# Flamingo block, attention of layers 0 to 2: TensorE's row-maximum tiles issued one at a time

### What does this kernel compute?

```python
# layer 0: 16 heads of 16; layer 1: 8 heads of 32; layer 2: 16 heads of 64
scores = jnp.einsum('bhqd,bhkd->bhqk', wq, wk) / jnp.sqrt(DEPTH)   # layer 2: no scale
scores = scores - (1.0 - vm) * NEG - causal                        # layer 0 only
probs = jax.nn.softmax(scores, axis=-1)
out = jnp.einsum('bhqk,bhkd->bhqd', probs, wv)
```

### What does the change do?

```diff
-    PER_TILE = (1, 2, 2, 1)
     PIECES = {1: {2: 0}, 2: {2: 0, 3: 1}, 3: {1: 0, 2: 1, 3: 2}}[taken]
...
+                def maximum_tile(s, n, ahead):
+
+                    if n < ahead:
+                        scores_for_max(pe, s + 1, s, *divmod(n, KC), smax_done, smax_ready)
+                    return n + 1
+
...
                         for j in range(HG):
                             scores(s, kt, j)
+                            next_one = maximum_tile(s, next_one, ahead)
                             if j in PIECES and kt:
                                 values(s, kt - 1, PIECES[j])
...
-
-                            for _ in range(PER_TILE[j]):
-                                if next_one < ahead:
-                                    scores_for_max(pe, s + 1, s, *divmod(next_one, KC), smax_done, smax_ready)
-                                    next_one += 1
+                            if j in PIECES or j == 3:
+                                next_one = maximum_tile(s, next_one, ahead)
                             if kt == TURN_AT and j == 0 and s + 1 in ahead_of:
                                 turn_maxima(pe, s, m_step, mT_ready)
```

### Where does the old version spend its time?

How to read it: one execution, slowest core, us unless ns; L and a number is a source line. 1 busy time by engine, 2 the same in 40 slices (tenths; PEclk the granted TensorE clock), 3 DMA queues, 4 the chain that set the end, 5 groups by cost and what they waited for, 6 DMA issues and landing times. The chain is left out here.

```text
span 5712.2 us, 70461 instructions
## 1 busy us (share of the span) xinstructions
PE 4502.0 (79%) x25718; PEld 1844.8 (32%) x25730; DVE 3736.0 (65%) x6102; ACT 2192.9 (38%) x3298; POOL 1802.8 (32%) x1155
## 2 busy tenths in 40 slices
PE   5887887637999878778999899978965666576775
PEld 2222222313222337322222222234433444344442
DVE  6787887564776130446777677722247998789885
ACT  1666665202466312434555445511112333233331
POOL 1101000020000000005656465510006877677772
PEclk7998998868899989979999899989987777678777
DMA  4111010002100003341020202030041000000000
GB/s 126 25 27 27 11 26 27 0 0 73 25 13 12 17 4 118 110 121 41 20 50 22 45 20 48 19 111 0 0 100 42 8 8 6 9 8 9 6 6 20
DMA packets 198889, 193.98 MB, mean 34 GB/s; under 512 B 66540, under 2 KB 170412, under 8 KB 197930
## 3 DMA queue, kind: packets, MB, share of 16 engines
q1 hardware_dynamic: 198570, 189.77, 12.8%
HBM read 123.53 MB, written 59.89 MB: 32 GB/s over the span
## 5 line engine op out<-in xcount | busy, mean ns | idle before, releaser
L1101 ACT ACTIVATE a2e_st<-ps,fp_cols 128x512 f32<-128x512 f32 (+1 forms) x832 | 546.5, 685 | 554.9 <-PE ps L978 554.7
L778 DVE TENSOR_REDUCE a2mx_part<-ps 128x1 f32<-128x512 f32 x1088 | 581.2, 569 | 238.4 <-PE ps L760 235.7
L2140 ACT ACTIVATE e_heads<-ps 128x1024 f32<-128x1024 f32 (+1 forms) x416 | 403.1, 1021 | 867.6 <-PE ps L2096 867.6
L903 POOL TENSOR_TENSOR a2acc<-a2acc,a2e_st 128x1536 f32<-128x1536 f32 (+1 forms) x176 | 618.8, 3516 | 326.0 <-ACT a2e_st L1101 323.8
L2193 POOL TENSOR_TENSOR sum_a<-e_heads 128x1024 f32<-128x1024 f32 (+1 forms) x208 | 487.4, 2343 | 704.3 <-ACT e_heads L2140 704.2
L2096 PE MATMUL ps<-max_top,neg_identb 128*128 128x512 bf16 (+1 forms) x832 | 297.0, 494 | 354.0 <-DVE max_top L2155 264.0
L2197 POOL TENSOR_TENSOR sum_a<-sum_a 128x512 f32<-128x512 f32 (+5 forms) x624 | 508.8, 815 | 48.9
L786 DVE CUSTOM_DVE_ANT_0 ps<-ps,pad_row 128x512 f32<-128x512 f32 (+1 forms) x816 | 458.6, 604 | 90.0 <-PE ps L760 77.7
L978 PE MATMUL ps<-a2q_st,a2k_st 128*128 128x512 f16 (+3 forms) x1664 | 494.6, 383 | 14.5 <-issue 9.7
L2176 DVE TENSOR_TENSOR e_heads<-e_heads,ps 128x2048 f32<-128x2048 f32 (+1 forms) x208 | 475.7, 2287 | 7.2
L1003 PE MATMUL ps<-a2e_st,a2v_st 128*64 128x512 f32 (+1 forms) x1664 | 449.8, 620 | 0.0
(11 more groups left out here) (362 smaller groups left out, 6831.6 us busy)
## 6 DMA issues: line engine op xcount, KB each, us to landing
w<-in_L_ffn_w SPq DMA_DIRECT2D x16, 1024.0 KB, 7.4
a2q_st<-scr_q SPq DMA_DIRECT2D x54, 256.0 KB, 4.8
a2k_st<-scr_k SPq DMA_DIRECT2D x15, 800.5 KB, 11.0
a2v_st<-scr_v SPq DMA_DIRECT2D x5, 1664.0 KB, 18.6
scr_k<-k_part SPq DMA_DIRECT2D x32, 256.0 KB, 2.4
scr_q<-q_part SPq DMA_DIRECT2D x32, 256.0 KB, 2.4
scr_o<-a2on SPq DMA_DIRECT2D x32, 256.0 KB, 2.2
attended<-scr_o SPq DMA_DIRECT2D x4, 2048.0 KB, 20.3
```

Source lines behind the costliest of these rows:

```text
L778: last = dve.tensor_reduce(to, src, AX.X, ALU.max)
L903: eng.tensor_tensor(a, first, e_st[0:kw, t % E_SLOTS, heads_, :], ALU.add).then_inc(mine, 1)
L1101: last = act.activation(to, src, ACT.Exp, scale=exp_scale[0:kw, :])
```

### How fast was the old version?

| what | before |
|---|---|
| time, median of 3 runs | 5709.89 us (5704.1 to 5716.18) |
| profiled execution: time / span | 5713.96 us / 5712.2 us |
| layer 0, 130 to 950 us: PE busy / DVE busy / granted clock | 707.72 us / 689.86 us / 0.93 |
| layer 1, 1440 to 1830 us: the same | 377.30 us / 285.70 us / 0.96 |
| layer 2, 2550 to 3720 us: the same | 1093.62 us / 823.51 us / 0.97 |
| VectorE's maximum of one tile, mean: layer 0 (L786, 512 keys for most) / layers 1 and 2 (L778, both sizes) | 604 ns / 569 ns |
| PE idle before the maximum tiles (L760) with VectorE's maximum as the releaser: a0 / a1 / a2 | 37.9 us / 4.6 us / 45.1 us |
| PE idle before the transpose (L768) in layer 0, until VectorE's last part (L813) | 49.9 us, 17 times |

### Did it help?

Run time went down by 1.1%.

The changed kernel takes 5642.73 us (median of four, 5639.3 to 5653.01) against 5709.1 us before (5704.1 to 5716.18): a ratio of 0.9886, 95% interval 0.9869 to 0.9903, so 66 us less. The profiled execution, the slowest of the four, took 5653.01 us with a span of 5651.2 us.

What follows compares the result with a forecast made beforehand. The prediction took TensorE to set the pace in layer 2 and VectorE in layer 0. Gains of 50 + 33 + 5 = 88 us gave 5622 us, range 5582 to 5672.

Steps and rivals of the forecast that it cites:

- Layer 2, 50 us forecast: In layer 2, a pair's second tile waits until VectorE empties a bank; 50 of 67 us counted as won.
- The discount to 50 us: In layer 2, about 0.39 us lost per key tile, 67 us in all, of which 50 us counted as won.
- Layer 1, 5 us forecast: Layer 1 has three banks and waits only 4.6 us; 5 us counted as won.
- Layer 0, 33 us forecast: In layer 0, VectorE runs dry for 0.54 us behind a value product; 33 us counted as won.
- A maximum tile issued ahead of the value product keeps a third bank full through it: In layer 0, the step said to keep VectorE supplied through the value product; 33 us counted as won.
- the some 92 short waits that the prediction counted: In layer 0, VectorE's waits of 0.5 us left after taking one long wait off each of 16 steps; 46 us.
- The way to a loss: In some 420 key tiles, TensorE held ahead of the value product, 0.25 us each, costs 105 us; chance of slower 0.06.

### Why was the prediction right in its total, and wrong about layer 0?

The main cause: in layer 2 TensorE hardly waits any more for VectorE to empty one of the two banks of the maximum tiles. From the first to the last transpose of its maxima that layer fell from 1150.3 to 1087.6 us, by 62.7 us where the medians differ by 66, and the waits for a bank listed in that stretch fell from 31.0 us to 0.3. With VectorE's maxima cut from 512 to 65 columns, and nothing moved on TensorE, the same stretch took 1078.3 us in the old order and 1076.1 us in the new one: the order costs next to nothing where the bank is free in time.

- **Layer 2, 50 us forecast, 62.7 us measured.** The prediction read a loss of 0.30 us from each pair of wide tiles and 0.48 us from each narrow and wide pair, 67 us in all; short maxima in the old order took away 72.0 us, so the sum of the waits was sized well. The discount to 50 us was too large. A maximum tile and the scores behind it take TensorE 0.65 us, and three wide maxima in a row take VectorE 1.94 us, 0.65 us each: the two engines fit. With the new order kept, cutting the maxima to 65 columns took off another 11.5 us, so at most that much waiting is left. TensorE's drawn busy time hid part of the wait: it fell by 23 us, from 1082.9 to 1059.4 us, though the work is the same.
- **Layer 1, 5 us forecast, 7.4 us measured** (368.1 to 360.7 us). The size came near by luck. The prediction took it from the 4.6 us that TensorE is listed as waiting for a bank, and these lie among the first step's maxima, which the change leaves alone; they are still 4.6 us after it. What the trace shows in the steps that were won is a wide tile held behind a narrow one: from the narrow tile to the scores behind the pair 0.52 us passed where 0.26 would do, too short a wait to be listed, and with scores between the two tiles the wide one starts 0.25 us after these scores. No run tested this by itself.
- **Layer 0, 33 us forecast, none measured** (802.0 and 802.1 us). The prediction was right that VectorE sets the pace in most of that layer: where another order of the tiles made its gaps smaller in sum, two key tiles fell from 7.11 to 6.89 us. On the causal diagonal, where TensorE adds mask matmuls, two key tiles took 7.40 to 7.44 us in each of the three orders. The step that failed is "A maximum tile issued ahead of the value product keeps a third bank full through it". The tile was issued there, and VectorE still ran dry behind the value product, for 0.32 us instead of 0.54, since one of the three full banks there holds a narrow tile of 65 keys, which lasts VectorE only about 0.2 us. The 0.22 us won in each of the some 92 short waits that the prediction counted would have been 20 us, not 33. And the prediction looked at the gap ahead of it alone, not at what the new order did elsewhere: the fourth head's scores now come between a narrow tile and the wide one after it, and the step from one maximum to the next grew from 0.22 to 0.43 us there. Two key tiles took 7.11 us before and after. With the wide tile put right behind the narrow one again, and the tile ahead of the value product kept, they took 6.89 us and the layer 789.0 us.
- **The way to a loss** (a full bank ahead of the value product holds TensorE) did not show in layers 1 and 2. In layer 0 TensorE does wait there (0.23 us listed at 515.13), but VectorE's two key tiles take 7.11 us with it as without.
- The total, 88 us forecast and 66 measured, is inside the range since layer 0's missing 33 us were partly made up by 13 us more in layer 2 and 2 us more in layer 1. That the terms made up for each other is luck. The three stretches give 70 us; the other 4 us are within what the untouched rest of the kernel varies by.

Two statements of the Trainium skill bear on this. Its page "TensorE: Matmul & The Clock Gate", section "The mechanism", says that matmuls start and end strictly in program order; the trace agrees, since the scores behind a pair of wide tiles in layer 2, which needed nothing from VectorE, started only after the pair's held tile, 0.74 us after the pair's start in the kernel before and 0.43 us after it in the same order with VectorE's maxima cut short. The same page of the Trainium skill, section "Wait — 56ns, not 53.3ns?", gives 215.7 ns from start to start for 512 columns at 2.4 GHz; the trace agrees, with 0.22 us (3267.26 to 3267.48 us in the changed kernel) at a granted clock of 0.98 over layer 2's stretch.

### What carries over to other kernels?

Where one engine fills a small ring of buffers that another empties, space the fills by about the time of one emptying: with two banks, 0.65 us from one tile's start to the next against 0.65 us of VectorE's work for a tile removed nearly all of the wait. Where the emptying engine sets the pace, count its gaps over a whole period of the pattern, with short tiles told from long ones, before a gap is called won: an instruction taken out of one gap may stand in the next. A visible wait of 0.32 us before a pipelined matmul cost about 0.48 us, and in layer 1 a wait that cost 0.26 us was not listed at all, so read losses from start to start. And before a wait is counted as won, look where in the kernel it lies: layer 1's listed waits lay ahead of the code that was changed.

### What did the runs show that was not expected?

- A narrow tile is not a cheap tile for the schedule: its maximum frees VectorE after about 0.2 us, and the next wide tile must already be there. In layer 0 the 0.22 us of scores behind such a tile took back what the change won elsewhere.
- A value product in f32 starts 0.31 us after a maximum tile of 512 columns (3267.91 to 3268.22), where scores start 0.22 us after one (3267.26 to 3267.48). What the 0.09 us between the two are was not tested.
- The part of the kernel behind layer 2 varied by 19 us between the six profiles, in which its code was the same (1978.3 to 1997.3 us).
